# A graph attention layer on eight cores: scores on VectorE only, a first maximum over 20 tiles, p tables in PSUM

## The chip, the cores and the metric

The kernel runs on all 8 cores of one Trainium2 chip (two dies of four cores). Each core computes 1024 of the 8192 output rows and needs nothing from the others. The metric is the device time in microseconds of the slowest core. The engines are PE (TensorE: matmuls, with PEld for its weight loads), DVE (VectorE), ACT (ScalarE), POOL (GpSimd) and SP (SyncE, which here issues all DMA).

## The reference, cut to what matters

```python
Wh = h @ W_w.T                                   # h: 8192 x 128
si = Wh @ a1
sj = Wh @ a2
e = si[:, None] + sj[None, :]
e = jnp.where(e >= 0, e, 0.2 * e)
e_masked = jnp.where(adj == 0, -1e9, e)          # adj: 8192 x 8192 int32, 0 or 1
alpha = jax.nn.softmax(e_masked, axis=1)
agg = alpha @ Wh                                 # (rows with no neighbour: 0; every row has itself)
elu = jnp.where(agg > 0, agg, jnp.expm1(agg))
return _layer_norm(h + elu, gamma, beta)
```

## The kernel before, in words

A core has its 1024 rows as 8 blocks of 128 (OWN = 8) and goes over the 8192 columns in 64 tiles of 128 (NT). x is rotated so that the core's own rows are tiles 0 to 7. A tile's adjacency is turned on the host: 128 columns on the partitions, 1024 own rows along the free dimension, int32, 512 KB; it lies in a ring of 20 buffers (BUFS). x stays resident in `x_sb`, with one free column per tile.

The softmax is split into factors, so that no 1024-wide exponential is needed in each tile. With s the score of a column (x times v2 = W'a2), si that of a row and M a maximum of s, the weight of a pair is the larger of two products: up to a factor of the row it is max(p(row), g(column)) times q(column), where p = exp(-0.8 max(si + M, 0)), g = exp(0.8 (s - M)) and q = exp(0.2 (s - M)). DVE makes max(p, g) and masks it by a minimum with the adjacency taken as unsigned integer (`weights`, one instruction of 128x1024 for each tile). ACT scales the tile of x by q (`scale_tile`). PE multiplies the weights of each block (stationary) with the scaled x and its q column (`product`, 128x129, float32, two instructions in the trace for each), and adds all 64 tiles up in PSUM (`acc`). The weights lie in a ring of 12 (SLOTS), so DVE can be 12 tiles ahead of PE.

M would need all scores first. So there are two stages: stage 0 takes M over the first FIRST = 12 tiles, stage 1 over all 64. Between them, `acc` is multiplied by a factor for each row (`shrink`; ACT, 8 instructions, L441), which PE awaits block by block at tile FIRST.

Opening: PE computes v1 and v2 (into `work`); it turns the own rows, computes their scores spread over all partitions (L310, si_ps) and, by 8 small matmuls, as columns (L313, si_cols); then comes the turn of the column maximum (L249). DVE scores groups 0 to 2 (12 tiles; one instruction of 128x128 with a sum for each, L463) and takes the maximum (`part_max`, `whole_max`: maximum, `gap`, half of `rise`), and then scores group 3. Groups 4 to 7 (32 tiles) are multiplied on POOL, 8 tiles in one instruction (L635), and summed up on ACT (L382). DVE scores groups 8 and 9 ahead of tile 7 (LATE_AT); the second maximum comes ahead of tile 9 (TOP_AT), in PE's order of instructions and in DVE's. The first stage's p table is in SBUF (`p_first`), the second's in PSUM (`si_ps`).

The order of loads is a list on SP's queue (LOADS): x0 x1 x2 a0 a1 x3 a2 x4 ..., then only adjacency; the load of tile t waits for the weights of tile t - 20.

End: for all but the last ENDS = 8 tiles PE goes tile by tile; the last 8 tiles are done block by block (`end_block`), so that the blocks are complete one after another. A part (PARTS) is two blocks. For each part ACT takes the sums out of PSUM, PE turns them and multiplies by W' (`turn`, `project`), ACT makes exp and relu of the projection (L405, L411), and DVE joins them with x and normalises: denominator, two adds, statistics, variance, `centre` and, after POOL's power for 1/sqrt (L617), `scale` (L568). SP stores the part. The turn and projection of a part are put between later blocks.

Of the kernel before, what the change touches and what calls it, by code (L numbers as in the profile page):

```python
# [14 lines left out]
P = 128  # L15
# [15 lines left out]
ENDS = 8  # L31

FIRST = 12
STAGES = [(0, FIRST), (FIRST, NT)]

GROUPS = [(0, 4), (4, 4), (8, 4), (12, 8), (20, 8), (28, 8), (36, 8), (44, 8), (52, 8), (60, 4)]
XB = 8
POOL_GROUPS = (4, 5, 6, 7)
EARLY_GROUPS = (0, 1, 2)
CHAIN_GROUP = 3  # L40
LATE_GROUPS = (8, 9)
LATE_AT = 7
TOP_AT = 9

LOADS = ["x0", "x1", "x2", "a0", "a1", "x3", "a2", "x4", "a3", "x5", "a4", "x6", "a5", "x7", "a6", "a7", "x8", "x9"]
LOADS += [f"a{t}" for t in range(8, 24)] + ["tail"] + [f"a{t}" for t in range(24, NT)]

PARTS = [(0, 2), (2, 4), (4, 6), (6, 8)]


def stage_of(t):

    return 0 if t < FIRST else 1


def gat_kernel(nc, x_flat, adj_t, w, w_t, a_cols, gamma, beta, out):

    ctx = ExitStack()
    with ctx:  # L59
# [13 lines left out]
        products = sb("products", [P, 2, XB, D])  # L73
        junk = sb("junk", [P, 2, XB, D])
        sums = sb("sums", [P, OWN, DB])
        agg, work = (sb(name, [P, OWN, D]) for name in ("agg", "work"))
        xt_own = sb("xt_own", [P, ROWS])
        p_first = sb("p_first", [P, ROWS])
# [6 lines left out]
        zeros = sb("zeros", [P, 2 * DB], BF16)  # L85
# [23 lines left out]
        num_t = xt_own[:, :].rearrange("p (b k) -> p b k", k=D)  # L109
        v1_wide, v2_row = (work[:, n, :] for n in range(2))  # L110
        v_ps, max_ps = misc_ps[:, 0:2 * D], misc_ps[:, 2 * D:3 * D]
        own_ps = (acc[:, 0, :], acc[:, 1, :])

        turn_ps = [misc_ps[:, :], acc[:, 0, :], misc_ps[:, :], acc[:, 0, :]]
        proj_ps = [col_ps[:, :], acc[:, 1, :], col_ps[:, :], acc[:, 1, :]]
# [8 lines left out]
        own_turned = sem("own_turned")  # L124
        own_ready = sem("own_ready")
        si_done = sem("si_done")
        cols_done = sem("cols_done")
        cols_ready = sem("cols_ready")
        product_ready = sem("product_ready")
        score_dve = sem("score_dve")  # L130
        score_act = sem("score_act")
# [4 lines left out]
        rise_act = sem("rise_act")  # L136
        rise_dve = sem("rise_dve")
# [35 lines left out]
        def acc_of(b):  # L173

            return acc[:, b // 2, b % 2 * DB:(b % 2 + 1) * DB]
# [158 lines left out]
        def _(act):  # L334
# [90 lines left out]
            for t in range(4):  # L425
                scale_tile(t)
# [260 lines left out]
```

## Time and profile before

| | |
|---|---|
| median of 3 runs (lowest, highest) | 159.72 us (158.83, 162.08) |
| the profiled execution | 159.42 us |
| its span, slowest core (core 3) | 157.4 us |
| spans of all cores | 155.1 to 157.4 us |
| busy on core 3: PE, DVE, ACT, POOL | 132.6, 110.7, 45.9, 12.9 us |
| read from memory by core 3 | 38.04 MB |

The profiled execution's time is 2.0 us longer than the span of its slowest core, which runs from its first to its last instruction. The profile shows one core at a time; unless said otherwise it is core 3. A line number such as L243 is a line of the kernel before; every product of a tile has L243. "x16" is a count of instructions. An entry in brackets behind an instruction says how long its engine had been idle and which instruction released it. The granted clock of TensorE is given as a share of 2.4 GHz.

### The profile page before, as it was taken

Reading aid. Unit: us, or ns where it says so; the run is one execution under the profiler, and the core shown is the slowest. Engines: PE = TensorE matmul, PEld = TensorE weight load, DVE = VectorE, ACT = ScalarE, POOL = GpSimd, SP = SyncE. Lnnn points to the kernel's source line nnn. Section 1 sums busy time; section 2 is a strip of 40 time slices with the busy share of each in tenths; the row PEclk is TensorE's granted clock in tenths of the full one; section 3 lists DMA queues with packets and bytes.
Section 4 is the critical chain, followed back from the end, with each engine's and each line's share of the span. In section 5 each row is a group of like instructions: output and inputs, shape, how many; then the busy total and the mean of one; then the engine's idle time right before and its main releaser. Section 6 shows DMA issues by size and latency. Waiting matters only on the chain.

```text
span 157.4 us, 2820 instructions; the slowest of 8 cores (155.1 to 157.4 us)
## 1 busy us (share of the span) xinstructions
PE 132.6 (84%) x1088; PEld 127.7 (81%) x1088; DVE 110.7 (70%) x194; ACT 45.9 (29%) x180; POOL 12.9 (8%) x16
## 2 busy tenths in 40 slices
PE   0799109799949799999999999999999999999700
PEld 0549009699949799999999999999999999999600
DVE  0430999999299999867797887888786820047793
ACT  3210999910070899930000000000000000144520
POOL 2000557300000000000000000000000000001111
PEclk9999999999999999999999999999999999999995
DMA  3999999999999989999999999999999500001111
GB/s 41 243 297 320 312 331 315 329 335 316 341 355 332 316 174 301 342 235 312 330 342 350 340 331 334 334 347 347 319 282 316 184 0 4 0 0 33 33 35 33
DMA packets 12477, 38.75 MB, mean 246 GB/s; under 512 B 1456, under 2 KB 2992, under 8 KB 12464
## 3 DMA queue, kind: packets, MB, share of 16 engines
q1 hardware_dynamic: 12464, 38.57, 76.7%
q8 instruction: 8, 0.13, 0.4%
q14 instruction: 5, 0.04, 0.1%
HBM read 38.04 MB, written 0.52 MB: 245 GB/s over the span
## 4 chain that ended last, share of the span: by engine, by line
PE 78%; DVE 10%; issue 4%; DMA 3%; ACT 1%; SPq 1%; POOLq 0%; POOL 0%; DVEq 0%; ACTq 0%
PE acc L243 71%; DVE wgt L496 7%; DMA x_sb<-x_flat 3%; PE si_ps L310 2%; PE col_ps L313 2%; DVE junk L463 1%; DVE agg L484 1%; PE acc L303 1%; PE col_ps L288 1%; PE misc_ps L249 1%; POOLq L59 0%; POOL rstd L617 0%; ACT work L405 0%; ACT acc L441 0%; DVE top L478 0%
## 5 line engine op out<-in xcount | busy, mean ns | idle before, releaser
L243 PE MATMUL acc<-x_sb,wgt 128*128 128x129 f32 x896 | 102.0, 275 | 3.4 <-DVE wgt L496 2.5
L243 PEld LDWEIGHTS acc<-x_sb,wgt 128*128 128x128 f32 x896 | 100.9, 192 | 3.9 <-DVE wgt L496 2.9
L496 DVE SCALAR_TENSOR_TENSOR wgt<-si_ps,g_cols,adj_sb 128x1024 f32<-128x1024 f32 x52 | 65.6, 1282 | 12.7 <-DMA adj_sb<-adj_t 11.6
L243 PE MATMUL acc<-own_scaled,wgt 128*128 128x129 f32 x128 | 16.7, 296 | 7.9 <-DVE wgt L496 7.9
L243 PEld LDWEIGHTS acc<-own_scaled,wgt 128*128 128x128 f32 x128 | 16.2, 209 | 8.8 <-ACT own_scaled L373 7.3
L390 ACT COPY sums<-acc 128x258 f32<-128x258 f32 x4 | 1.5, 374 | 70.8 <-PE acc L243 70.8
L496 DVE SCALAR_TENSOR_TENSOR wgt<-p_first,g_cols,adj_sb 128x1024 f32<-128x1024 f32 (+1 forms) x13 | 20.5, 1625 | 0.1
L373 ACT ACTIVATE x_sb<-x_sb,q_cols 128x128 f32<-128x128 f32 x56 | 16.8, 413 | 0.0
L463 DVE CUSTOM_DVE_ANT_0 junk<-x_sb,work 128x128 f32<-128x128 f32 x32 | 9.1, 345 | 6.3 <-ACT work L415 5.8
L617 POOL TENSOR_TENSOR rstd<-var_eps,minus_half 128x2 f32<-128x2 f32 x4 | 2.9, 724 | 122.7 <-DVE var_eps L552 122.7
L635 POOL TENSOR_TENSOR products<-x_sb,work 128x1024 f32<-128x1024 f32 x4 | 9.0, 2257 | 18.2 <-DMA x_sb<-x_flat 18.2
L382 ACT ACTIVATE products<-products 128x128 f32<-128x128 f32 x32 | 9.4, 294 | 0.5 <-POOL products L635 0.4
L478 DVE TENSOR_REDUCE top<-misc_ps 128x1 f32<-128x128 f32 x2 | 0.6, 292 | 9.3 <-PE misc_ps L249 9.3
L515 DVE TENSOR_SCALAR den<-sums 128x2 f32<-128x2 f32 x4 | 0.6, 162 | 8.4 <-ACT sums L390 8.4
L382 ACT ACTIVATION_READ_ACCUMULATOR products<-products 128x1 f32 x32 | 6.0, 186 | 0.0
L524 DVE SCALAR_TENSOR_TENSOR work<-work,x_sb 128x256 f32<-128x256 f32 x4 | 1.7, 426 | 5.9 <-ACT work L405 5.8
L336 ACT ACTIVATE agg<-si_ps,top 128x512 f32<-128x512 f32 x2 | 1.4, 688 | 12.2 <-DVE top L478 12.2
L313 PEld LDWEIGHTS col_ps<-work,xt_own 128*128 128x128 f32 x16 | 3.7, 334 | 1.0 <-issue 1.0
L293 PE MATMUL misc_ps<-w_sb,a_sb 128*128 128x128 f32 x2 | 0.8, 502 | 4.3 <-DMA w_sb<-w 4.3
L293 PEld LDWEIGHTS misc_ps<-w_sb,a_sb 128*128 128x128 f32 x2 | 0.5, 312 | 4.3 <-DMA w_sb<-w 4.3
L310 PE MATMUL si_ps<-xt_own,work 128*128 128x512 f32 x4 | 3.6, 1061 | 0.0
L441 ACT ACTIVATE acc<-acc,shrink 128x129 f32<-128x129 f32 x8 | 2.2, 357 | 4.4 <-PE acc L243 4.4
(59 smaller groups left out, 54.8 us busy)
## 6 DMA issues: line engine op xcount, KB each, us to landing
adj_sb<-adj_t SPq DMA_DIRECT2D x64, 512.0 KB, 18.7
x_sb<-x_flat SPq DMA_DIRECT2D x6, 516.0 KB, 14.1
x_sb<-x_flat SPq DMA_DIRECT2D x4, 258.0 KB, 5.3
out<-work SPq DMA_DIRECT2D x4, 128.0 KB, 1.9
w_sb<-w SPq DMA_DIRECT2D x1, 64.0 KB, 3.0
wt_sb<-w_t SPq DMA_DIRECT2D x1, 64.0 KB, 17.3
gamma_sb<-gamma SPq DMA_DIRECT2D x1, 64.0 KB, 17.1
beta_sb<-beta SPq DMA_DIRECT2D x1, 64.0 KB, 17.7
```

Source lines behind the costliest of these rows:

```text
L243: return nc.tensor.matmul(acc_of(b), wgt[:, t % SLOTS, b * P:(b + 1) * P], table_of(t), start=False, stop=t == NT - 1, skip_group_check=True)
L249: nc.tensor.matmul(max_ps, top[:, 2 * s:2 * s + 1].broadcast_to([P, P]), ident[:, :], start=True, stop=True).then_inc(max_done, 1)
L310: nc.tensor.matmul(si_ps[:, halves(h)], v1_wide, xt_own[:, halves(h)], start=True, stop=True).then_inc(si_done, 1)
L313: mm = nc.tensor.matmul(col_ps[:, b:b + 1], xt_own[:, b * P:(b + 1) * P], v1_wide[:, 0:1], start=True, stop=True)
L373: nc.scalar.activation(table_of(t)[:, 0:D], x_sb[:, t, 0:D], ACT.Copy, scale=q_cols[:, t:t + 1]).then_inc(scaled, 1)
L382: ins = nc.scalar.activation(products[:, i % 2, k, :], products[:, i % 2, k, :], ACT.Copy, accum_out=s_cols[:, first + k:first + k + 1])
L441: nc.scalar.activation(acc_of(b), acc_of(b), ACT.Copy, scale=shrink[:, 1, b:b + 1]).then_inc(rescaled, 1)
L463: ins = nc.vector.tensor_tensor_reduce(junk[:, i % 2, k, :], x_sb[:, first + k, 0:D], v2_row, 1.0, 0.0, ALU.mult, ALU.add, s_cols[:, first ...
L496: return nc.vector.scalar_tensor_tensor(out=wgt[:, t % SLOTS, part], in0=(p_first, si_ps)[s][:, part], scalar=g_cols[:, t:t + 1], in1=adj_ ...
L524: nc.vector.scalar_tensor_tensor(out=work[:, b0:b1, :], in0=work[:, b0:b1, :], scalar=1.0, in1=x_sb[:, b0:b1, 0:D], op0=ALU.min, op1=ALU.a ...
L617: nc.gpsimd.tensor_tensor(rstd[:, b0:b1], var_eps[:, b0:b1], minus_half[:, b0:b1], ALU.pow).then_inc(rstd_ready, 1)
L635: nc.gpsimd.tensor_tensor(products[:, i % 2, :, :], x_sb[:, first:first + count, 0:D], v2_wide, ALU.mult).then_inc(product_ready, 1)
```

## The change

- FIRST is 20. All x groups have 4 tiles. SP loads x0 to x4, a0, x5, a1, x6, and then one x group ahead of each second adjacency tile, until all 16 are in.
- All scores are on DVE: groups 0 to 4 ahead of the first maximum, 5 and 6 around it, and one group after each odd tile from 1 to 17. POOL's products and ACT's sums are gone. The second maximum is ahead of tile 19.
- The own-row scores are 8 DVE instructions that give columns (`own_score`). PE spreads each column over all partitions by a matmul with the identity (`spread`), into `p_one`; ACT copies them to `si_sb`. PE's turning of own rows and the matmuls of L310 and L313 are gone. Both halves of `rise` are on DVE.
- The p tables of both stages are in PSUM (`p_one`, `p_two`). A part's sums are in a bank of their own, up to 3 blocks.
- PE computes products of zeros in the opening (`warm`: 7, 4, 2, 2 and 10 of 387 columns), whose results `clear` overwrites.
- The last 6 tiles are done by block, not 8. Parts have 3, 2, 2 and 1 blocks; the turn of part 2 stands behind the last block. For parts 0 and 1 POOL does the normalisation (`normalise`, 3 instructions for each block) in line with its powers.

```diff
-ENDS = 8
-
-FIRST = 12
+ENDS = 6
+
+FIRST = 20
...
+def loads_of():
+
+    order = [f"x{n}" for n in range(FIRST_GROUPS)] + ["a0", f"x{FIRST_GROUPS}", "a1", f"x{FIRST_GROUPS + 1}"]
+    for t in range(2, NT):
+        n = LATE_FROM + (t - 2) // 2
+        if t % 2 == 0 and n < len(GROUPS):
+            order.append(f"x{n}")
+        order.append(f"a{t}")
+        if t == 30:
+            order.append("tail")
+    return order
...
+PARTS = [(0, 3), (3, 5), (5, 7), (7, 8)]
+BY_POOL = (0, 1)
...
         acc = ps("acc", [P, BANKS, 512])
-        si_ps = ps("si_ps", [P, ROWS])
-        misc_ps = ps("misc_ps", [P, 512])
-        col_ps = ps("col_ps", [P, 512])
+        p_one = ps("p_one", [P, ROWS])
+        p_two = ps("p_two", [P, ROWS])
...
+            def warm(count):
+
+                for n in range(count):
+                    nc.tensor.matmul(acc[:, n % BANKS, 0:3 * DB], zeros[:, 0:P], zeros[:, :], start=True, stop=True,
+                                     skip_group_check=True)
+
+            def spread(h):
+
+                pe.wait_ge(si_scored, h + 1)
+                for b in range(h * OWN // 2, (h + 1) * OWN // 2):
+                    mm = nc.tensor.matmul(p_one[:, b * P:(b + 1) * P], si_cols[:, b:b + 1].broadcast_to([P, P]),
+                                          ident[:, :], start=True, stop=True)
+                mm.then_inc(si_wide, 1)
...
-                        pe.wait_ge(rescaled, b + 2)
+                    if t == FIRST:
+
+                        pe.wait_ge(rescaled, PARTS[part_of(b)][1])
                     mm = product(t, b)
...
+            pe.wait_ge(consts_ready, 3)
+            warm(7)
             pe.wait_ge(w_loaded, 16 * 2)
...
+            for n in range(2):
+                mm = nc.tensor.matmul(v_ps[:, n * D:(n + 1) * D], a_sb[:, n:n + 1].broadcast_to([P, P]), w_sb[:, :],
                                       start=True, stop=True)
...
+            mm.then_inc(v_done, 1)
+            warm(4)
+            spread(0)
+            warm(2)
+            spread(1)
+            warm(2)
             column_max(0)
+            warm(10)
             clear()
             for t in range(NT - ENDS):
...
-            for b in range(OWN):
+            for b in range(4):
                 end_block(b)
-                if b >= 2:
-                    (turn, project)[b % 2](b // 2 - 1)
+            turn(0)
+            end_block(4)
+            project(0)
+            end_block(5)
+            turn(1)
+            end_block(6)
+            project(1)
+            end_block(7)
+            turn(2)
             turn(3)
+            project(2)
             project(3)
...
             def p_half(s, h):
-                p_out = p_first if s == 0 else si_ps
-
-                act.wait_ge((rise_act, rise_dve)[h], s + 1)
-                nc.scalar.activation(p_out[:, halves(h)], rise[:, halves(h)], ACT.Exp,
+
+                act.wait_ge(rise_ready, 2 * s + h + 1)
+                nc.scalar.activation((p_one, p_two)[s][:, halves(h)], rise[:, halves(h)], ACT.Exp,
                                      scale=SLOPE - 1.0).then_inc(p_ready, 1)
 
             def factors(s):
                 t0, t1 = STAGES[s]
 
-                act.wait_ge(top_ready, s + 1)
-                act.wait_ge(si_done, 2)
-                rise_half(s, 0)
                 act.wait_ge(gap_ready, s + 1)
                 nc.scalar.activation(g_cols[:, t0:t1], gap[:, t0:t1], ACT.Exp,
                                      scale=1.0 - SLOPE).then_inc(g_ready, 1)
+                nc.scalar.activation(q_cols[:, t0:t1], gap[:, t0:t1], ACT.Exp, scale=SLOPE).then_inc(q_ready, 1)
                 p_half(s, 0)
                 p_half(s, 1)
-                nc.scalar.activation(q_cols[:, t0:t1], gap[:, t0:t1], ACT.Exp, scale=SLOPE).then_inc(q_ready, 1)
...
+            nc.scalar.copy(work[:, 0:2, :].rearrange("p n k -> p (n k)"), v_ps).then_inc(v_ready, 1)
             for h in range(2):
...
+                act.wait_ge(si_wide, h + 1)
+                nc.scalar.copy(si_sb[:, halves(h)], p_one[:, halves(h)]).then_inc(si_kept, 1)
...
-            for t in range(4):
+            for t in range(FIRST):
                 scale_tile(t)
-            for i in range(len(POOL_GROUPS)):
-                accumulate(i)
-                for t in range(4 + 2 * i, 6 + 2 * i):
-                    scale_tile(t)
...
-            for k in range(len(PARTS)):
-                take_turned(k)
-                if k + 1 < len(PARTS):
-                    take_sums(k + 1)
+            take_turned(0)
+            take_sums(1)
+            exponential(0)
+            positive(0)
+            take_turned(1)
+            take_sums(2)
+            exponential(1)
+            positive(1)
+            take_sums(3)
+            take_turned(2)
+            take_turned(3)
+            for k in (2, 3):
                 exponential(k)
                 positive(k)
...
+            def own_score(h):
+
+                dve.wait_ge(x_loaded[h], 16)
+                for k in range(XB):
+                    b = h * XB + k
+                    ins = nc.vector.tensor_tensor_reduce(junk[:, 2 + h, k, :], x_sb[:, b, 0:D], v1_row, 1.0, 0.0,
+                                                         ALU.mult, ALU.add, si_cols[:, b:b + 1])
+                ins.then_inc(si_scored, 1)
...
-                dve.wait_ge(si_done, 2)
-                nc.vector.tensor_scalar(rise[:, halves(1)], si_ps[:, halves(1)], top[:, 2 * s + 1:2 * s + 2], 0.0,
-                                        ALU.add, ALU.max).then_inc(rise_dve, 1)
+                for h in range(2):
+                    dve.wait_ge(si_kept, h + 1)
+                    nc.vector.tensor_scalar(rise[:, halves(h)], si_sb[:, halves(h)], top[:, 2 * s + 1:2 * s + 2], 0.0,
+                                            ALU.add, ALU.max).then_inc(rise_ready, 1)
...
-                return nc.vector.scalar_tensor_tensor(out=wgt[:, t % SLOTS, part], in0=(p_first, si_ps)[s][:, part],
+                return nc.vector.scalar_tensor_tensor(out=wgt[:, t % SLOTS, part], in0=(p_one, p_two)[s][:, part],
...
-            for i, n in enumerate(EARLY_GROUPS):
-                score(n, i)
-            part_max(0, len(EARLY_GROUPS))
+            for n in range(FIRST_GROUPS):
+                if n < 2:
+                    own_score(n)
+                score(n)
+            part_max(0)
+            score(FIRST_GROUPS)
             whole_max(0)
-            score(CHAIN_GROUP, 3)
+            score(FIRST_GROUPS + 1)
...
+                if t % 2 == 1 and t <= LAST_SCORED:
+                    score(LATE_FROM + t // 2)
+                if t == LAST_SCORED:
+                    part_max(1)
...
                 invert(k)
-                if k > 0:
+                if k - 1 >= len(BY_POOL):
                     scale(k - 1)
-                for step in (add_exponential, add_positive, statistics, moments, variance, centre):
+                for step in (add_exponential, add_positive, statistics, moments, variance):
                     step(k)
+                if k not in BY_POOL:
+                    centre(k)
             scale(len(PARTS) - 1)
...
+            def normalise(k):
+                b0, b1 = PARTS[k]
+
+                pool.wait_ge(rstd_ready, k + 1)
+                for b in range(b0, b1):
+                    nc.gpsimd.tensor_scalar(work[:, b, :], agg[:, b, :], mean_var[:, b, 0:1], rstd[:, b:b + 1],
+                                            ALU.subtract, ALU.mult).then_inc(normal, 1)
+                for row, before, after in ((gamma_sb, normal, stretched), (beta_sb, stretched, out_ready)):
+                    for b in range(b0, b1):
+                        pool.wait_ge(before, b + 1)
+                        nc.gpsimd.tensor_tensor(work[:, b, :], work[:, b, :], row[:, :],
+                                                ALU.mult if row is gamma_sb else ALU.add).then_inc(after, 1)
...
+            pool.wait_ge(tail_loaded, 16 * 3)
             for k in range(len(PARTS)):
                 deviation(k)
+                if k in BY_POOL:
+                    normalise(k)
```

## Rows read from the trace of the kernel before

**Rows 1.** The cores: span, mean granted TensorE clock.

```profile
core 3: 157.4 us, clock 0.987
...
core 7: 155.1 us, clock 0.965
```

**Rows 2.** The page, first part, core 3: busy us, share of the span.

```profile
PE 132.6 (84%) x1088; PEld 127.7 (81%) x1088; DVE 110.7 (70%) x194; ACT 45.9 (29%) x180; POOL 12.9 (8%) x16
```

**Rows 3.** The chain that ended last, core 3: start us, us, what.

```profile
30.10 12.77 PE acc L243 x112
...
42.87 0.24 PE misc_ps L249 x2
...
45.61 2.05 PE acc L243 x16
...
51.63 0.61 ACT acc L441 x2
...
52.38 84.37 PE acc L243 x752
```

**Rows 4.** The same chain on core 7.

```profile
50.04 84.37 PE acc L243 x752
```

**Rows 5.** Timeline of the opening, core 3: start, us, engine, what [idle before].

```profile
1.18 0.29 POOL L622 TENSOR_SCALAR_AFFINE_SELECT ident<-ident 128x128 f32<-128x128 f32 x1 [0.24 <-POOL ident L620]
...
5.83 0.29 DVE L463 CUSTOM_DVE_ANT_0 junk<-x_sb,work 128x128 f32<-128x128 f32 x1 [5.83 <-ACT work L415]
...
6.04 0.29 DVE L463 CUSTOM_DVE_ANT_0 junk<-x_sb,work 128x128 f32<-128x128 f32 x1
...
8.11 3.62 PE L310 MATMUL si_ps<-xt_own,work 128*128 128x512 f32 x4
...
11.52 3.41 PE L313 MATMUL col_ps<-work,xt_own 128*128 128x1 f32 x16
...
14.80 0.77 PE L249 MATMUL misc_ps<-ident,top 128*128 128x128 f32 x2
...
17.03 2.23 POOL L635 TENSOR_TENSOR products<-x_sb,work 128x1024 f32<-128x1024 f32 x1 [15.25 <-DMA x_sb<-x_flat]
...
17.16 2.25 DVE L463 CUSTOM_DVE_ANT_0 junk<-x_sb,work 128x128 f32<-128x128 f32 x1
...
23.28 5.75 PE L243 MATMUL acc<-own_scaled,wgt 128*128 128x129 f32 x32 [6.85 <-DVE wgt L496]
```

**Rows 6.** The page, costliest groups, core 3: busy us, mean ns, idle before.

```profile
L496 DVE SCALAR_TENSOR_TENSOR wgt<-p_first,g_cols,adj_sb 128x1024 f32<-128x1024 f32 (+1 forms) x13 | 20.5, 1625 | 0.1
...
L617 POOL TENSOR_TENSOR rstd<-var_eps,minus_half 128x2 f32<-128x2 f32 x4 | 2.9, 724 | 122.7 <-DVE var_eps L552 122.7
```

**Rows 7.** Timeline of VectorE, core 3, behind the second stage's start.

```profile
48.76 8.43 DVE L496 SCALAR_TENSOR_TENSOR wgt<-si_ps,g_cols,adj_sb 128x1024 f32<-128x1024 f32 x7
...
66.34 2.61 DVE L496 SCALAR_TENSOR_TENSOR wgt<-si_ps,g_cols,adj_sb 128x1024 f32<-128x1024 f32 x2 [0.54 <-DMA adj_sb<-adj_t]
```

**Rows 8.** The page, core 3: GB/s in 40 slices of the span.

```profile
GB/s 41 243 297 320 312 331 315 329 335 316 341 355 332 316 174 301 342 235 312 330 342 350 340 331 334 334 347 347 319 282 316 184 0 4 0 0 33 33 35 33
```

**Rows 9.** The page, DMA issues: KB each, us from issue to landing.

```profile
adj_sb<-adj_t SPq DMA_DIRECT2D x64, 512.0 KB, 18.7
...
x_sb<-x_flat SPq DMA_DIRECT2D x4, 258.0 KB, 5.3
```

**Rows 10.** Timeline of the end, core 3.

```profile
145.28 1.95 PE L243 MATMUL acc<-x_sb,wgt 128*128 128x129 f32 x16
...
147.72 0.62 ACT L405 ACTIVATE work<-col_ps,rden 128x128 f32<-128x128 f32 x2
...
150.71 0.16 DVE L515 TENSOR_SCALAR den<-sums 128x2 f32<-128x2 f32 x1
...
154.56 0.61 DVE L568 SCALAR_TENSOR_TENSOR work<-work,rstd,beta_sb 128x128 f32<-128x128 f32 x2 [0.32 <-POOL rstd L617]
```

**Rows 11.** Core 0, one stretch: us, busy of each engine, PEclk, DMA, GB/s.

```profile
44.00:56.00 12.00, 11.16 (x84) 10.99 (x84) 12.00 (x11) 6.30 (x24) 0.00 (x0) 0.86 1.00 335
```

More of the change, by code:

```diff
@@ L30, with part_of @@
 SLOTS = 12
-ENDS = 8
-FIRST = 12
+ENDS = 6
+FIRST = 20
 STAGES = [(0, FIRST), (FIRST, NT)]
[L36 to L48, printed above, removed]
+XB = 4
+GROUPS = [(t, XB) for t in range(0, NT, XB)]
+FIRST_GROUPS = FIRST // XB
+CHAIN_GROUPS = 2
+LATE_FROM = FIRST_GROUPS + CHAIN_GROUPS
+LAST_SCORED = 2 * (len(GROUPS) - LATE_FROM) - 1
+TOP_AT = FIRST - 1
+def loads_of():
[10 more added lines that the diff above has]
+BY_POOL = (0, 1)
 def stage_of(t):
     return 0 if t < FIRST else 1
+def part_of(b):
+    return next(k for k, (b0, b1) in enumerate(PARTS) if b < b1)
 def gat_kernel(nc, x_flat, adj_t, w, w_t, a_cols, gamma, beta, out):
@@ L103, in gat_kernel @@
         acc = ps("acc", [P, BANKS, 512])
-        si_ps = ps("si_ps", [P, ROWS])
-        misc_ps = ps("misc_ps", [P, 512])
-        col_ps = ps("col_ps", [P, 512])
+        p_one = ps("p_one", [P, ROWS])
+        p_two = ps("p_two", [P, ROWS])
         rise = agg[:, :, :].rearrange("p b k -> p (b k)")
[L109 to L115, printed above, removed]
+        v1_row, v2_row = (work[:, n, :] for n in range(2))
+        v_ps, max_ps = p_two[:, 0:2 * D], p_two[:, 512:512 + P]
+        turn_ps = [(p_one, p_two)[k % 2][:, 0:512] for k in range(len(PARTS))]
+        proj_ps = [(p_one, p_two)[k % 2][:, 512:1024] for k in range(len(PARTS))]
         w_loaded = sem("w_loaded")
@@ L218, in _ @@
             sp.dma_start(w_sb[:, :], w).then_inc(w_loaded, 16)
-            for load in LOADS:
+            for load in loads_of():
                 if load == "tail":
@@ L374, in scale_tile @@
                                      scale=q_cols[:, t:t + 1]).then_inc(scaled, 1)
-            def accumulate(i):
-                n = POOL_GROUPS[i]
-                first, count = GROUPS[n]
-                act.wait_ge(product_ready, i + 1)
-                for k in range(count):
-                    ins = nc.scalar.activation(products[:, i % 2, k, :], products[:, i % 2, k, :], ACT.Copy,
-                                               accum_out=s_cols[:, first + k:first + k + 1])
-                ins.then_inc(score_act, 1)
             def take_sums(k):
@@ L581, in _ @@
                 dve.wait_ge(p_ready, h + 1)
[L582 removed]
+                weights(0, halves(h)).then_inc(half_ready, 1)
             dve.wait_ge(half_ready, 2)
@@ L585, in _ @@
             for t in range(1, NT):
-                if t == LATE_AT:
-                    for i, n in enumerate(LATE_GROUPS):
-                        score(n, len(EARLY_GROUPS) + 1 + i)
-                    dve.wait_ge(score_act, len(POOL_GROUPS))
-                    part_max(1, len(EARLY_GROUPS) + 1 + len(LATE_GROUPS))
                 if t == TOP_AT:
```

114 lines of the change are left out of this document (35 added, 79 removed).

## The prediction

> **What bounds the kernel now.** I read the cores first: spans of 155.1 to 157.4 us, core 3 the longest although its granted clock is the highest, so the clock does not order the cores [rows 1]. The profiled execution took 159.42 us, 2.0 more than core 3's span; the median of the runs is 159.72, so sums made against 159.42 stand for both. The page says which engine is full: PE 84%, VectorE 70% [rows 2]. The chain shows where. From 52.38 us on core 3 the chain is PE alone, 752 matmul instructions in 84.37 us, 0.1122 us each; a tile has 16 (two for each of 8 blocks), so 1.795 us [rows 3]. Core 7 has the same 84.37 us from 50.04 on [rows 4]. Everything before that stretch costs its full length, and nothing inside it can be gained without fewer matmuls. Ahead of it 12 tiles have been done, 21.5 us of PE work, so core 3 loses 30.8 us in the opening and core 7 28.5 us.
>
> The timeline says how [rows 5]. On core 3 the own-row scores (3.62 us) and their columns (3.41 us) hold PE until 14.9 us, and the column maximum, which needs nothing of them, runs only behind them, at 14.80. Then one VectorE score takes 2.25 us, where its neighbours take 0.28, beside GpSimd's first product of 2.23 us (there are four). PE's first product is at 23.28, and its next long run begins only at 30.10 [rows 3]. The tables of the first stage take 20.5 us for 12 tiles [rows 6]; later, back to back, a table takes 8.43 / 7 = 1.20 us [rows 7].
>
> The second limit is the memory. The slices (3.935 us each) show a mean of 323 GB/s from slice 16 to 31 [rows 8]. A tile of adjacency is 0.524 MB [rows 9], so 1.62 us, below PE's 1.795; with the x that rides along a tile costs more.
>
> **The change, part by part.**
>
> *Products on GpSimd and accumulations on ScalarE go.* 32 scores move to VectorE at 0.213 us from one start to the next [rows 5]: 6.8 us, and 8 own-row scores are new, 1.7 us. What goes is the blocking: VectorE's 13 first-stage tables took 20.5 us for 12 tiles; at 1.20 it is 14.4, and 2.0 on the one score: 8.1 us [rows 5 to 7]. So VectorE's sum is about even, but it has 9 of the 16 groups behind the first tile, where they can be spread. The Trainium skill, "SBUF — State Buffer", section "Who interferes with whom", says that a VectorE instruction with two SBUF inputs and a GpSimd instruction that reads SBUF exclude each other for their whole length; the long score agrees, and by it the tables' 6.1 us would go by the p table's move to PSUM alone.
>
> *Opening.* v arrives when it did, at 5.8 us [rows 5]. VectorE then has 20 + 8 scores, 28 x 0.213 = 6.0, and a maximum of 0.17: 12.0. PE's maximum is no longer behind the own-row work: about 12.5. But VectorE first scores x5, which is queued behind a0. Bytes up to x5: 0.065 + 6 x 0.264 + 0.524 = 2.17 MB. A transfer lands after its bytes were moved: x4 of before, 3.49 MB down the queue, was waited for until 17.03, when the slices had moved 3.95 (0.46 MB late, 1.4 us), and tile 26, 18.65 MB down, until 66.34, when they had moved 19.48 (0.83 MB late, 2.5 us) [rows 5, 7 to 9]. So x5 lands near 12.7 and its group ends at 13.6. Then maximum 0.3, gap 0.25, two rise halves of at most 0.66 each (half of a 1024-wide table is 0.6), giving 15.4; group 6 runs to 16.4 (x6 lands about 15.3). ScalarE, behind the halves: two exponentials of 0.6, two joins, one scaled tile: 16.9. PE's first product comes at about 17, against 23.28. The zero products (25, and 4 to clear, of 387 columns; a column a cycle, 0.16 us at 2.4 GHz or 0.32 at 1.2, is my estimate) lie in waits for w, for the scores and for tile 0; the ten behind the maximum and the clear end by 17 even at the low level. Without that cover they cost up to 2 us of start, which the next step absorbs.
>
> *First stage, 20 tiles.* In this queue two adjacency tiles and one x group, 1.31 MB, stand for each two tiles: 4.0 us at 325 GB/s, 2.0 us a tile. VectorE needs 2 x 1.20 + 4 x 0.213 + 0.1 = 3.35 us for the two, PE 3.6. So the loads set the pace here, and PE's start only matters if later than about 19 us. Bytes up to tile 19: 0.065 + 4.227 + 20 x 0.524 = 14.8 MB, moved by 49.8 us by the slices [rows 8], landed 1.4 to 2.5 us later: 51.8, and tile 18 at 50.2. Table 18 is ready at 51.5, PE ends it at 53.3. Then the second maximum stands between tiles 18 and 19, as it stood between 8 and 9: column maximum 0.25, maximum 0.3, gap 0.25, halves 0.7 to 1.3 and table 1.2, about 2.9 us, against 2.74 in the chain now (42.87 to 45.61) [rows 3]. PE ends tile 19 at 58.2. The rescale lets PE go after three blocks, not two: 0.8 + 0.27 = 1.0 [rows 3]. Tile 20 starts at 59.2; in the kernel before it started at 52.38 + 8 x 1.795 = 66.7 on core 3, 64.4 on core 7. Gain 7.5 on core 3.
>
> *Rest of the products.* 44 x 1.795 = 79.0. The last table must be there when PE has done tile 57, at 127.4. The last load: 23.3 MB behind tile 19, at 323 GB/s 72 us, so 124, table at 125.2. Six tiles by block, not eight, move this deadline 3.6 us later; it is needed here, with 2.2 us to spare. The ring of 20 buffers, which caused the hole of 174 GB/s near 57 us [rows 8], no longer delays loads, as VectorE keeps up. Turns and projections that still lie between blocks: five blocks of three instructions, 15 x 0.112 = 1.7. Last product at 59.2 + 79.0 + 1.7 = 139.9, against 147.23.
>
> *Tail.* Now 155.17 - 147.23 = 7.9 us to VectorE's last write, and 2.2 for the store [rows 10]. After: the turn and projection of part 2 come behind the last product, so its exponentials start 1.3 us after it (turns, a copy, a projection), not 0.5 as at 147.72 (+0.8); the last part has one block (4.46 us from its denominator at 150.71 to the end now; one block less of each of its operations saves about 1.0). So 7.7, if GpSimd keeps up. It now normalises five blocks with 15 operations of 128 elements in line ahead of the power of part 2. Its queue is served in order. Counted from the last product's end: part 0's projection ends at -4.7 (three blocks of 12 instructions, one turn and one projection lie behind it), its variance, as an estimate from the steps of three blocks, 3.6 later, at -1.1, its power at -0.4; then come 15 operations of c each and two powers of 0.72: part 2's power is done at 1.04 + 15c. Its variance is there at 1.6 + 2.6 = 4.2, so it could be done at 4.9. The slip is 15c - 3.8. Bounds of c: the product row scaled by elements, 2.23 / 8 = 0.28, slip 0.4; the power's 0.72 for two elements, slip 7.0 [rows 5, 6]. I take 0.40, nearer the product row, which is the same kind: slip 2.2. The same section of the skill speaks against this step: part 1's and 2's two adds have two SBUF inputs, and by it each could wait for one GpSimd operation, up to 1.6 us more, 155.2 in all where the sum here has 153.6.
>
> End of span: 139.9 + 7.7 + slip 2.2 + store 2.2 = 152.0, less 0.4 for a store of one block (between 0 and 1): 151.6; with 2.0 around it 153.6 us.
>
> **Rivals.**
> - *GpSimd holds the end.* If an operation costs c = 0.96 (the power's 0.72 and the 0.24 for which a GpSimd operation waits for the one before it [rows 5, 6]), the slip is 10.6, 8.4 more than taken: 162.0, slower. It decides from c = 0.81. For it: the power row; against it: the product row and the 0.29 of a 128-wide select [rows 5]. With c = 0.72 it is 158.4.
> - *The clock falls in the gaps.* Core 0 has 0.86 of the granted clock from 44 to 56 us, behind its maximum stall: 12 x 0.14 / 0.5 = 3.4 us at 1.2 GHz, 1.7 us lost [rows 11]. Here PE waits for loads in most tiles of the first stage and 2.9 us at the maximum. Two such spells, one behind tile 19, cost up to 3: 156.6. The Trainium skill, "TensorE: Matmul & The Clock Gate", Part 1, says that the half rate is the default and activity releases it; by it the zero products help the opening and the waits of the first stage give this rival's 156.6. Against it: core 3 has 0.987 in the mean with the longest waits of all [rows 1].
> - *The loads are the end.* At 305 GB/s, the mean of slices 17 to 20 (235, 312, 330, 342 [rows 8]), tile 19 lands 2.8 us later, and the last load, at 131, ends 2.2 us behind PE's need: 158.6; half of that lag is 156.1. Against it: the mean of 323.
> - *The opening does not shrink* (late x5, cold own-row spread): start at 21 instead of 17 costs 2 us: 155.6, inside the range.
>
> **Chances.** Forecast 0.66 (150.5 to 156), clock 0.12, loads 0.12, GpSimd 0.10 (half of it beyond 159.7). Range 150.3 to 158.0: from c = 0.28 and a landing 1 us earlier, to both middle rivals. A measurement tells about 2% from no change; the bounds are 156.5 and 162.9. Faster 0.79, same 0.15, slower 0.06.
>
> **What would show it.** First product at 17 us; no GpSimd work before the tail and no VectorE table above 1.3 us; short waits of VectorE for adjacency through tiles 1 to 18; one stall near 53 to 56; then 704 instructions at 0.112 us without a wait from 59 us; last product near 140; in the tail the power of part 2 waiting for GpSimd's own queue. I am wrong if tile 20 starts after 62 (first stage), if PE waits near 127 (loads), or if the tail is over 13 us (GpSimd).

## The result, and the profile after

The changed kernel takes 162.8 us (median of 4 runs, 162.34 to 163.51), the kernel before 159.84 (158.83 to 162.08): ratio 1.021 [1.014, 1.028]. The forecast was 153.6 with a range of 150.3 to 158.0 and a chance of 0.79 for faster by over 2%. The time lies outside the range, and on the other side. In some executions of a kernel, as in the one of 162.08 us, the cores of one die show a lower clock and take longer; all ratios and intervals here leave such executions out.

The cores first. The slowest is core 2; the profiled execution took 162.34 us, 1.8 more than its span. Line numbers in the rows below are those of the kernel that was profiled. Compare [rows 1].

```profile
core 0: 157.8 us, clock 0.963
...
core 2: 160.5 us, clock 0.942
```

The page of core 2: engines, clock and GB/s in 40 slices (4.01 us each), and costliest groups. Compare [rows 2, 6, 8, 9].

```profile
PE 135.2 (84%) x1101; PEld 128.4 (80%) x1101; DVE 109.9 (68%) x266; ACT 34.7 (22%) x112; POOL 12.7 (8%) x27
...
PEclk9999999999999995699999999999999999999555
...
GB/s 33 222 301 285 332 332 316 304 312 335 316 283 311 358 316 327 347 156 278 362 317 286 316 347 338 319 290 314 324 348 335 155 4 0 0 4 2 49 33 49
...
L506 DVE SCALAR_TENSOR_TENSOR wgt<-p_one,g_cols,adj_sb 128x1024 f32<-128x1024 f32 (+1 forms) x21 | 25.4, 1231 | 5.3 <-DMA adj_sb<-adj_t 5.0
...
L638 POOL TENSOR_SCALAR work<-agg,mean_var,rstd 128x128 f32<-128x128 f32 x5 | 4.1, 831 | 0.2
...
x_sb<-x_flat SPq DMA_DIRECT2D x16, 258.0 KB, 11.5
```

What was planned is there: no first-stage table above 1.3 us, and no GpSimd work between the constants of the opening (1.1 us) and the tail. But the clock has a dip from 60 to 68 us, the transfers still have a hole (156 GB/s, 68 to 72 us), and POOL is busy with instructions of 0.83 us for 128 elements.

The chain of core 2 around the second maximum (start us, us, what). Compare [rows 3].

```profile
52.82 1.30 DVE wgt L506
...
54.16 2.05 PE acc L265 x16
56.21 0.24 PE p_two L271 x2
...
56.47 0.30 DVE top L487
...
56.95 0.88 DVE agg L494 x2
57.83 1.21 DVE wgt L506
...
59.08 2.98 PE acc L265 x16
...
62.14 0.87 ACT acc L434 x3
...
63.14 75.28 PE acc L265 x656
```

The table of tile 18 starts at 52.82 and is ready at 54.1 (forecast 51.5). Tile 19 takes 2.98 us, where 16 instructions elsewhere take 1.8. The steady stretch begins at 63.14 (forecast 59.2) and costs 0.1148 us an instruction, not 0.1122, because it begins at the low clock, 0.50 of full speed (busy of each engine in 6 us, the last three columns PEclk, DMA share and GB/s):

```profile
60.00:66.00 6.00, 4.89 (x24) 4.62 (x23) 6.00 (x6) 4.60 (x18) 0.00 (x0) 0.50 1.00 339
```

The tail of core 2, from the timeline; the last product ends at 145.4. Compare [rows 10].

```profile
147.84 1.71 POOL L643 TENSOR_TENSOR work<-work,gamma_sb 128x128 f32<-128x128 f32 x3
...
149.51 1.27 POOL L643 TENSOR_TENSOR work<-work,beta_sb 128x128 f32<-128x128 f32 x3
...
150.00 0.39 DVE L562 TENSOR_SCALAR var_eps<-mean_var 128x2 f32<-128x2 f32 x1
150.31 0.89 DVE L568 SCALAR_TENSOR_TENSOR work<-agg,mean_var,gamma_sb 128x128 f32<-128x128 f32 x2
...
151.62 1.58 POOL L638 TENSOR_SCALAR work<-agg,mean_var,rstd 128x128 f32<-128x128 f32 x2
...
154.81 0.72 POOL L630 TENSOR_TENSOR rstd<-var_eps,minus_half 128x2 f32<-128x2 f32 x1
155.56 0.62 DVE L578 SCALAR_TENSOR_TENSOR work<-work,rstd,beta_sb 128x128 f32<-128x128 f32 x2 [4.11 <-POOL rstd L630]
```

Part 2's variance is there by 150.4, its power begins at 154.81: 4.4 us in GpSimd's queue, with VectorE idle for 4.11.

Two points cut the run into parts that can be compared between kernels: the end of the last product (the last PE group of `acc` in the timeline, start plus duration) and the rest of the span behind it, here called the tail. "Tile 20" is the start of the first product behind the rescale. From the profile of each kernel, all 8 cores:

| kernel | tile 20 | last product, median (latest) | tail |
|---|---|---|---|
| before | | 145.6 (147.2) | 10.2 |
| after | 61.2 to 63.7 | 144.1 (145.4) | 15.05 |
| no GpSimd normalisation | 60.5 to 62.2 | 141.3 (143.9) | 12.1 |
| x in loads of 8 tiles | 60.8 to 62.6 | 143.0 (145.4) | 14.95 |
| maximum one tile earlier | 57.9 to 59.3 | 140.2 (142.2) | 15.0 |
| both | 57.7 to 59.8 | 139.9 (140.9) | 12.1 |
| both, 8 tiles by block | 57.8 to 58.7 | 145.6 (146.4) | 10.7 |
| both, small constants last | 57.7 to 59.3 | 139.1 (139.8) | 12.1 |
| before, maximum earlier | | 143.2 (145.5) | 10.2 |

A tail is the same on all cores of a kernel within 0.3 us; the last product is not. Against before, the change won 1.5 us at the median last product and lost 4.85 behind it.

### The profile page after: what moved, and what is told of

Read it like the earlier page. It is cut to its first block, busy times and chain, and to the rows that moved or that the text cites. A ratio compares the mean times of both kernels' runs of the same rounds, so it can differ in the third digit from the quotient of the medians.

```text
span 160.5 us, 2869 instructions; the slowest of 8 cores (157.8 to 160.5 us)
## 1 busy us (share of the span) xinstructions
PE 135.2 (84%) x1101; PEld 128.4 (80%) x1101; DVE 109.9 (68%) x266; ACT 34.7 (22%) x112; POOL 12.7 (8%) x27
## 4 chain that ended last, share of the span: by engine, by line
PE 52%; SPq 20%; DMA 11%; POOL 7%; DVE 4%; issue 3%; ACT 2%; POOLq 0%; DVEq 0%; ACTq 0%
PE acc L265 51%; SPq L215 13%; DMA adj_sb<-adj_t 11%; SPq L208 7%; POOL work L643 3%; POOL work L638 3%; DVE wgt L506 2%; POOL rstd L630 1%; ACT work L405 1%; DVE agg L494 1%; ACT acc L434 1%; ACT agg L411 0%; PE p_one L310 0%; DVE stats L551 0%; POOLq L75 0%
## 5 line engine op out<-in xcount | busy, mean ns | idle before, releaser
L265 PE MATMUL acc<-x_sb,wgt 128*128 128x129 f32 x896 | 105.6, 280 | 5.8 <-DVE wgt L506 4.6
L506 DVE SCALAR_TENSOR_TENSOR wgt<-p_two,g_cols,adj_sb 128x1024 f32<-128x1024 f32 x44 | 55.6, 1283 | 13.7 <-DMA adj_sb<-adj_t 13.5
L506 DVE SCALAR_TENSOR_TENSOR wgt<-p_one,g_cols,adj_sb 128x1024 f32<-128x1024 f32 (+1 forms) x21 | 25.4, 1231 | 5.3 <-DMA adj_sb<-adj_t 5.0
L473 DVE CUSTOM_DVE_ANT_0 junk<-x_sb,work 128x128 f32<-128x128 f32 x64 | 14.5, 288 | 0.1
L630 POOL TENSOR_TENSOR rstd<-var_eps,minus_half 128x2 f32<-128x2 f32 (+2 forms) x4 | 3.0, 739 | 144.5 <-DVE var_eps L562 144.5
L253 PE MATMUL acc<-zeros 128*128 128x387 bf16 x25 | 7.1, 432 | 1.9 <-POOL zeros L651 1.9
L461 DVE CUSTOM_DVE_ANT_0 junk<-x_sb,work 128x128 f32<-128x128 f32 x8 | 1.9, 289 | 7.7 <-ACT work L415 7.7
L473 DVE DVE_READ_ACCUMULATOR2_ANT s_cols<- 128x1 f32 x64 | 5.4, 84 | 0.0
L260 PEld LDWEIGHTS p_one<-ident,si_cols 128*128 128x128 f32 x16 | 3.5, 310 | 1.0 <-DVE si_cols L461 0.8
L638 POOL TENSOR_SCALAR work<-agg,mean_var,rstd 128x128 f32<-128x128 f32 x5 | 4.1, 831 | 0.2
L260 PE MATMUL p_one<-ident,si_cols 128*128 128x128 f32 x16 | 3.6, 401 | 0.1
## 6 DMA issues: line engine op xcount, KB each, us to landing
x_sb<-x_flat SPq DMA_DIRECT2D x16, 258.0 KB, 11.5
out<-work SPq DMA_DIRECT2D x2, 128.0 KB, 1.8
wt_sb<-w_t SPq DMA_DIRECT2D x1, 64.0 KB, 18.4
```

The lines of the kernel that those rows point to most:

```text
L253: nc.tensor.matmul(acc[:, n % BANKS, 0:3 * DB], zeros[:, 0:P], zeros[:, :], start=True, stop=True, skip_group_check=True)
L260: mm = nc.tensor.matmul(p_one[:, b * P:(b + 1) * P], si_cols[:, b:b + 1].broadcast_to([P, P]), ident[:, :], start=True, stop=True)
L265: return nc.tensor.matmul(acc_of(b), wgt[:, t % SLOTS, b * P:(b + 1) * P], table_of(t), start=False, stop=t == NT - 1, skip_group_check=True)
L461: ins = nc.vector.tensor_tensor_reduce(junk[:, 2 + h, k, :], x_sb[:, b, 0:D], v1_row, 1.0, 0.0, ALU.mult, ALU.add, si_cols[:, b:b + 1])
L473: ins = nc.vector.tensor_tensor_reduce(junk[:, n % 2, k, :], x_sb[:, t, 0:D], v2_row, 1.0, 0.0, ALU.mult, ALU.add, s_cols[:, t:t + 1])
L506: return nc.vector.scalar_tensor_tensor(out=wgt[:, t % SLOTS, part], in0=(p_one, p_two)[s][:, part], scalar=g_cols[:, t:t + 1], in1=adj_sb ...
```

## The experiments

Intervals are 95%. Kernels of one group below ran on one chip, beside the kernel before; each group had another chip, and the changed kernel itself was not run again. Kernels of different groups are therefore compared by their ratios to the kernel before.

**First group.** GpSimd's part in the tail is given back to VectorE.

```diff
-BY_POOL = (0, 1)
+BY_POOL = ()
...
-                if k - 1 >= len(BY_POOL):
+                if k > 0:
                     scale(k - 1)
```

> The changed kernel with GpSimd's normalisation back on VectorE (its parts 0 and 1 are centred and scaled like the others); all else is kept. Theory A (GpSimd's 15 operations, 8.7 us in its queue, hold the power of part 2): the tail from the last product to the end of the span falls from 15.1 to between 10 and 11.5 us, the last product stays at 143 to 145.4, and the time falls by 3.5 to 5 us, to about 158.5. Rival (the turn and projection of part 2 behind the last block set the tail): less than 1.5 us.

Measured 158.41 us, 0.995 [0.991, 0.999]: 2.6% less than 1.021. The tail is 12.1 us against 15.05. The stall in the middle stays, with its slow tile, as the chain of core 7 shows:

```profile
57.58 3.17 PE acc L265 x16
```

So GpSimd's instructions cost 2.95 us of tail. The rest of the 2.6% (about 1.2 us) lies ahead of the tail, where this edit changes nothing: the last product came at 141.3 us in the median, not at the expected 143 to 145.4. On this chip the table of tile 18 was ready at 52.3 to 52.7 us on all cores (53.1 to 54.5 in the changed kernel), and tile 19 was slow on three cores, not six. That part can't be put down to the edit. The tail missed its expectation too, 12.1 us for 10 to 11.5; why it does not come down to 10.2 is taken up below.

Next, x from tile 28 in loads of 8 tiles.

```diff
+XLOADS = [(t, 4) for t in range(0, 28, 4)] + [(28, 8), (36, 8), (44, 8), (52, 8), (60, 4)]
...
-                first, count = GROUPS[n]
+                first, count = XLOADS[n]
```

> The changed kernel with x from tile 28 on loaded 8 tiles at a time (4128 bytes a partition) instead of 4 (2064 bytes), one such load ahead of each fourth adjacency tile. Theory B (the smaller pieces of x cost the DMA engines time): the rate over the first 48 us rises from 281 to 287 GB/s by about half of what it lost against 295, to 288 or more, and the table of tile 18 starts about 1 us earlier. Rival (the rate fell for another reason, the smaller pieces being free): rate and time as in the changed kernel, within 1 us.

Measured 161.32 us, 1.014 [1.007, 1.022]. Busy of each engine in the first 48 us, core 7, the last three columns PEclk, DMA share and GB/s, without the edit (the kernel above, same chip):

```profile
0.00:48.00 48.00, 40.97 (x307) 35.28 (x307) 37.21 (x159) 10.49 (x30) 1.11 (x8) 1.00 0.92 291
```

The same stretch and core with x in loads of 8 tiles:

```profile
0.00:48.00 48.00, 39.11 (x302) 34.26 (x303) 37.14 (x159) 10.49 (x30) 1.10 (x8) 1.00 0.93 295
```

All cores: 290 to 294 without, 295 to 297 with. The rate rises by 1.5%, but tile 20 starts no earlier (60.8 us at best, against 60.5). The last product is no earlier either (143.0 us against 141.3 in the median), with tile 19 slow on six cores, not three. A mechanism that is real and buys nothing here.

Next, PE's column maximum one tile earlier. VectorE's part was already between the tables of tiles 18 and 19; PE now does its two instructions before tile 18's products, not behind them.

```diff
-                if t == TOP_AT:
+                if t == TOP_AT - 1:
                     column_max(1)
```

> The changed kernel with PE's second column maximum one tile earlier in its queue (ahead of tile 18, whose scores are all there, instead of ahead of tile 19); VectorE's part stays where it is. Theory C (VectorE waits for a maximum that stands behind a tile that PE has not begun, and PE then waits for VectorE): the stall ahead of tile 19 falls from 2.9 us to about 1, the clock does not fall behind it, and tile 20 starts 2 to 4 us earlier; time 2 to 4.5 us less, about 159. Rival (the loads set tile 20 anyway): no change over 0.7 us.

Measured 158.81 us, 0.999 [0.994, 1.003]. PE's timeline on core 6, tile 19, and then the last table:

```profile
54.71 2.05 PE L265 MATMUL acc<-x_sb,wgt 128*128 128x129 f32 x16 [0.41 <-DVE wgt L506]
57.87 4.37 PE L265 MATMUL acc<-x_sb,wgt 128*128 128x129 f32 x37 [1.11 <-ACT acc L434]
...
127.90 2.47 PE L265 MATMUL acc<-x_sb,wgt 128*128 128x129 f32 x14 [1.89 <-DVE wgt L506]
```

The stall falls from 2.65 us to at most 0.9, tile 19 takes 2.05 us on all cores, and tile 20 starts 2.2 us earlier than on the same chip without the edit (58.6 against 60.8 in the median), some 4 us earlier than in the changed kernel. On core 6 1.9 us of it is given back at the last table, and the clock falls behind that wait as well: the next 48 instructions take 7.27 us there, and 5.63 on the four other cores that wait 0.4 to 1.3 us. The loads are close behind.

Both edits together:

> The edits of the first and the third kernel together. If the tail and the stall are independent terms of the sum, the gains add: 6 to 9 us less than the changed kernel, 154 to 157. Rival: with the stall gone the last load decides (PE then waits near tile 58), and less than two thirds of the sum of the two gains is seen.

Measured 155.39 us, 0.977 [0.969, 0.984]. Singly they gave -4.1 and -3.6 us of 159 against 1.021; together -7.1. Within what the intervals allow (about 1 us each) they add up. On this chip alone, the second edit is worth 3.0 us with the first in place (158.4 to 155.4).

**Second group**, all starting from both edits. The small constants of the tail (three loads of 64 KB) go from behind tile 30 to behind tile 63.

```diff
-        if t == 30:
+        if t == NT - 1:
             order.append("tail")
```

> The kernel with both edits (no normalisation on GpSimd, maximum one tile earlier), and the three small loads of W', gamma and beta issued behind the last adjacency tile instead of ahead of tile 31. Theory D (the hole of 156 to 183 GB/s near 70 us, 174 near 57 us in the kernel before, is the landing of these small loads, and with the stall gone the last load decides the end of the tiled products): no slice between 60 and 110 us below 240 GB/s, the last table ready 1.5 to 2 us earlier, PE's wait near 126 us gone; time 1 to 2 us below that kernel's, ratio to the kernel before 0.964 to 0.971. Rival (the hole comes from loads that wait for a free buffer of the ring, as I forecast): the hole stays and the ratio is 0.9765 within 0.005.

Measured 153.51 us, 0.968 [0.964, 0.973]. The page's slices on core 7 (3.80 us each):

```profile
GB/s 32 244 271 336 304 336 328 344 316 351 322 285 305 365 319 331 352 342 323 339 331 358 271 327 318 328 356 338 332 311 376 242 35 0 0 0 0 58 35 52
```

The chain of the same core:

```profile
59.26 73.49 PE acc L265 x656
```

The hole near 70 us is gone, and PE goes from tile 20 to the end of block 2 without a wait, 0.112 us an instruction. The last table is ready at 123.5 to 124.2 us on all cores, against 126.8 to 128.2 with both edits alone. Most of these 3.4 us buy nothing, since PE had waited only 0 to 1.2 us: the last product is 0.8 us earlier in the median, and the intervals of the two ratios overlap. In the changed kernel the small loads are issued at 53.0 us and land 18.4 later, at 71.4: inside the hole. In the kernel before the first is issued at 41.0 and lands 17.3 later, at 58.3, inside its hole (55 to 59 us). The hole is absent in all four kernels that load them last, one of them the kernel before. So the hole is theirs, and not the work of the ring of 20 buffers, as I had it. The DMA engines are not idle in it: from 66 to 72 us of the changed kernel they are busy 0.89 of the time or more on every core and move 197 to 246 GB/s. Why three loads of 64 KB hold up a core's transfers for 4 us was not tried.

> The kernel with both edits, without the 25 products of zeros in the opening. If the loads set the pace of the first stage, PE's start and its clock in the opening do not matter until it starts later than 19 us: the first product shifts by less than 1.5 us, tile 18 is begun at the same time within 0.5 us, and the time is the same within 0.7 us. Rival (PE then runs its first tiles at 1.2 GHz, 3.6 us each, and does not catch up): 2 us or more longer.

(The zero products were taken out, but for the four that clear the sums.) Measured 154.5 us, 0.972 [0.969, 0.976], against 0.977 for the same kernel with them: no gain from them is seen. The granted clock of the first 48 us is 0.93 without them on seven cores and 0.96 to 1.00 with them, but PE waits for loads there at either level. The first product starts at 16.6 to 17.3 us without them and with them.

> The kernel with both edits, with the last 8 tiles by block instead of 6. If the last load has become the limit, the table of tile 63 is needed 3.6 us earlier, PE waits that much longer for it at tile 56, and the time rises by 2.5 to 3.6 us, ratio about 0.995. Rival (PE sets the end and the last load has time to spare): less than 1 us longer.

(ENDS is 8.) Measured 159.88 us, 1.006 [1.001, 1.010]. PE's timeline on core 4:

```profile
127.96 2.30 PE L265 MATMUL acc<-x_sb,wgt 128*128 128x129 f32 x9 [5.06 <-DVE wgt L506]
```

PE waits 4.1 to 5.1 us for the last table, where it waited 0 to 1.2: the deadline moved by about the forecast's 3.6. The clock falls behind this wait on all eight cores (64 instructions take 9.05 to 9.79 us, not 7.2), which the expectation did not have. The last product is 5.7 us later. But the tail is only 10.7 us, 1.4 less, so the time rises by 3% where 2 was expected.

> The kernel before with one edit: PE's second column maximum ahead of tile 8 instead of tile 9 in its queue. Theory C for this kernel: the stall of 2.5 to 2.7 us at tile 9 falls to about 0.8, PE sets everything behind it, and the time falls by 1.5 to 2.5 us, ratio 0.984 to 0.991. Rival (another wait takes its place, table 10 or the rescaling): within 0.5 us of the kernel before.

Measured 156.75 us, 0.986 [0.979, 0.992]. The edit of one line, without anything of the change, is worth 2.3 us in the kernel before: the last product comes 2.4 us earlier, and the tail stays.

**Third group**, first with GpSimd normalising part 0 only:

> The changed kernel with the column maximum ahead of tile 18 and with GpSimd normalising part 0 only (9 operations, not 15). Theory A (GpSimd's queue holds the power of part 2): in the changed kernel 15 operations of 0.58 us delayed that power by 4.6 us; with 9 of them the queue is free at about 1.04 + 9 x 0.58 = 6.3 us less one power and with part 1's work given back to VectorE, so a slip of 1 to 2 us is left: ratio 0.98 to 0.99, between 0.9765 (no such operation) and 0.9986 (15 of them). Rival (VectorE, relieved of three blocks, gains what GpSimd costs): 0.975 or below.

Only one of its four times can be compared, 157.2 us beside 158.3, so there is no interval; it would be 0.993, where 0.98 to 0.99 was expected. The tail is 14.0 us on all cores. The slip has another form: the power of part 1 waits behind part 0's nine instructions, and VectorE's first `scale` waits for it. So 0, 9 and 15 instructions give tails of 12.1, 14.0 and 15.05.

> The best version so far (no GpSimd normalisation, maximum ahead of tile 18, small constants loaded last; 0.968) with x from tile 28 on in loads of 8 tiles. Theory E (loads of 4 tiles of x cost 4% of the rate in the first 48 us): the table of tile 18 comes about 1 us earlier, ratio 0.962. Rival (PE and the clock set the rest, so an earlier table is lost in a longer wait elsewhere): 0.968.

Measured 153.33 us, 0.967 [0.962, 0.973]: no gain over 0.968, as the rival said, though the first 48 us run at 293 to 297 GB/s, not 288 to 292.

> The same best version with the first stage's p table in SBUF instead of PSUM, the one part of the change not yet tried. GpSimd does nothing in the first stage. Theory F (the tables were slow only beside GpSimd's products): tables keep 1.20 us each, ratio 0.968, and the move to PSUM brings nothing by itself. Rival (a table with p in SBUF is slower by itself, by more than a tenth): 20 tables at over 1.3 us each, which still hide behind the loads at 2.2 us a tile, but lengthen the stretch from the last load to the last table; ratio 0.970 to 0.975.

Measured 153.81 us, 0.972 [0.964, 0.979]. The page's group of first-stage tables:

```profile
L507 DVE SCALAR_TENSOR_TENSOR wgt<-p_first,g_cols,adj_sb 128x1024 f32<-128x1024 f32 (+1 forms) x21 | 25.5, 1230 | 4.7 <-DMA adj_sb<-adj_t 4.4
```

1230 ns with p in SBUF, 1231 with p in PSUM in the changed kernel. The tables had been slow beside GpSimd's products only; once those are gone the move to PSUM does nothing that these times show.

> The kernel before with two small edits: the column maximum one tile earlier, and the small constants of the tail loaded behind all adjacency. The first alone gave 0.986. Theory D (the small loads' landing costs 4 to 5 us of transfer, which the last tables then miss): PE's wait of 2.4 us for the table near 129 us goes, ratio 0.970 to 0.975. Rival (the last loads keep the end through their own pace): 0.986. If it comes to 0.97, the whole change of scores and stages is worth nothing beyond these two edits.

Measured 156.62 us, 0.987 [0.979, 0.995], no better than the first edit alone. PE's wait at the last table is gone (on all cores), but only two had shown one, 2.4 and 0.6 us. So the rest of the change is worth something: the same two edits give 0.987 on the old kernel and 0.968 on the new one without GpSimd's normalisation. Its last product is 3.6 us earlier (139.1 against 142.8) and its tail 1.9 longer. How much of the 3.6 is the opening, the stages or the six tiles by block was not taken apart.

## Why the prediction was wrong

The sum had 151.6 us of span, core 2 has 160.5: 8.9 us. Three steps failed in it: the loads of the first stage (2.6), the products behind the second maximum, which the sum took at the full clock (2.8), and the price of a GpSimd instruction (3.0). The last 0.5 lies in the rescale (0.1) and behind the power of part 2 (0.4). Two of its three signs of being wrong showed: tile 20 began after 62, at 63.1, and the tail was over 13 us, at 15.1. The third, a wait of PE near 127, showed on core 0 only (0.8 us, up to 130.2), as PE was late itself. By its steps:

- *Opening, right.* First product at 17.93 (forecast 17), tables at 1.2 us, scores and maximum as counted. But its worth was read off core 3 of before, whose first product at 23.28 and last at 147.23 are the latest of all [rows 5, 10]. Six other cores of before start between 15.96 and 17.56, so the start itself gains nothing there, and the median last product is 145.6. This did not enter the sum, but it made the gain look larger and safer than it was.
- *First stage, failed: +2.6.* Tile 18 was ready at 54.1, not 51.5. The slices of before had given the rate, and I took 325 GB/s; all cores moved 281 to 287 in the first 48 us, 294 to 297 before. The smaller x loads account for some 1.5 points of that 4%. The same list ran at 290 to 294 on another chip, with the table of tile 18 ready at 52.6 on core 7, still 1.1 late. The rest stays open.
- *Second maximum, right in length, wrong in what it does: +1.2 and +1.6.* The stall was 2.65 us idle, and the clock fell behind it. Of the 1.2, 0.25 is no matter of the clock: the first 16 instructions behind a wait take 2.05 us at full clock too [rows 3]. In the changed kernel tile 19 takes 2.05, 2.63, 2.96, 2.05, 3.69, 3.62, 2.67 and 3.63 us on cores 0 to 7 behind that stall; where it is 0.9 or less, in the eight kernels with the earlier maximum and a first stage of 20 tiles, 2.05 on all 64 cores. The stretch behind begins at the low level too: 1.6 us more to the last product. I had this as a rival (the clock falls in the gaps) with 0.12 and 3 us; its size was right. "Core 3 has 0.987 with the longest waits" was weak evidence: it is one core. In the same profile all eight cores have the stall of 2.52 us at the maximum, and behind it 48 instructions take 7.3 us on cores 0, 1 and 5 and 5.9 on the other five, core 3 among them. The Trainium skill, "TensorE: Matmul & The Clock Gate", Part 1, says that the half rate is the default and that activity releases it. The traces agree: the clock falls behind the stall, if not on every core, and in the opening it was 0.96 to 1.00 with the zero products and 0.93 without, where it was worth nothing.
- *Rescale, right* (1.08 us for 1.0).
- *Last table, failed, hidden here.* It was to be ready at 125.2, 2.2 us ahead of PE; it is ready at 128.0 to 130.1, on core 2 at 129.2. PE does not wait there on core 2 only because it is later still. Once tile 20 comes at 58, PE waits up to 1.2 us. The sum left the small constants out of the stream: with them behind everything else the last table is ready at 123.5 to 124.2.
- *GpSimd in the tail, the term of the sum that was mis-sized: +3.0.* The formula held. Fifteen instructions took 5.42 + 3.19 = 8.6 us, c = 0.57 where I took 0.40; 1.04 + 15c puts the end of part 2's power 9.6 us behind the last product, measured 155.53 - 145.4 = 10.1, forecast 4.9 + 2.2 = 7.1. I took c from a product of 1024 elements divided by eight, which hides what an instruction costs by itself: a two-input one has 0.42 to 0.57 us, a one-input one with two columns of scalars 0.83. The select of 0.29 misled as well. Taking the instructions away gives back 2.95 and not 8.6, since VectorE then does their work and reaches part 2's variance 6.2 us behind the last product, not 5.0.
- *VectorE in the tail, failed too, hidden here: 2.6 of 9.5.* Without GpSimd's part the sum says 7.7 + 2.2 - 0.4 = 9.5, and the tail is 12.1. The timeline of VectorE and ScalarE in the kernel with all three edits, core 7, last product at 139.8:

```profile
140.66 0.42 DVE L534 SCALAR_TENSOR_TENSOR work<-work,x_sb 128x256 f32<-128x256 f32 x1
...
142.99 0.16 DVE L525 TENSOR_SCALAR den<-sums 128x2 f32<-128x2 f32 x1
...
143.44 0.63 ACT L405 ACTIVATE work<-p_one,rden 128x128 f32<-128x128 f32 x2 [1.78 <-DVE rden L528]
...
146.44 0.14 DVE L525 TENSOR_SCALAR den<-sums 128x1 f32<-128x1 f32 x1
```

  At the last product's end VectorE has not begun part 1's adds. A part of two blocks takes it 3.45 us (142.99 to 146.44), and PE with six tiles by block delivers two blocks with a turn and a projection in 3.35, behind a first part of three blocks that starts VectorE late. So part 2's exponentials start 3.7 us behind the last product (143.44 - 139.77), not 1.3. In the kernel before PE took 4.2 us for two blocks with their turn and projection, and VectorE had two parts left, not three. Fewer tiles by block buy time for the last load (about 4 us) and give 1.4 back in the tail (12.1 against 10.7).

The exclusion by the Trainium skill, "SBUF — State Buffer", "Who interferes with whom", had been weighed with up to 1.6 us more in the tail. The trace shows less: the two adds take 0.43 and 0.49 us, beside 0.42 and 0.43 without GpSimd; `var_eps` and the two L568 behind it take 0.39 and 0.89 instead of 0.17 and 0.60, and GpSimd's three multiplications beside the adds 1.71 instead of the 1.27 of the next three. In the first stage the runs agree with the rule: 1.6 us a table in the mean with p in SBUF beside GpSimd's products [rows 6], 1.23 us once GpSimd was silent.

The mechanisms were nearly all named, loads, clock and GpSimd each as a rival. They were priced as alternatives with one chance each, but nothing made them exclusive. The range was said to reach to both middle rivals, yet even with half of the loads' lag the two add up to 153.6 + 3.0 + 2.5 = 159.1, beyond its end at 158.0 (and its lower end, from c = 0.28 and a landing 1 us earlier, would be 150.8, not 150.3). At their measured sizes loads, clock and GpSimd alone give 156.2, 156.4 or 156.6 us, all inside the range, and the three together (2.6 + 2.8 + 3.0) 162.0. The profiled execution took 162.34.

## What to carry over

Ask of each rival whether it excludes the others; those that don't are added for the upper end. Before taking a gain from the slowest core, look where its lateness lies and whether the other cores have it. An instruction that PE needs only for a maximum or a turn goes into its queue ahead of the last products that can run meanwhile, and a helper engine is given tail work only if its queue does not also hold something that the critical engine waits for.

## What the runs showed of the hardware

- GpSimd takes 0.83 us for a subtract-and-multiply of 128x128 with two scalar columns, and 0.42 to 0.57 for a two-input instruction of the same size; VectorE takes 0.29 to 0.35 for one with two inputs and a scalar column.
- Behind a PE stall of 2.65 us at the second maximum the clock fell on 15 of 24 cores (three kernels), behind 2.52 us on 3 of 8 in the kernel before, behind 0.9 us or less on none of 64. At the last table it fell behind waits of 1.89 and 1.95 us and not behind one of 2.36: the length of one wait does not settle it. With 8 tiles by block, behind waits of 4 to 5 us, 64 matmul instructions took 9.05 to 9.79 us on all eight cores instead of 7.2.
- Three small loads landing among 512 KB ones leave a hole of 4 us or more; its lowest slice is at 135 to 183 GB/s in seven of the ten profiles that have it, and at 63, 24 and 19 in the other three; which wait it turns into depends on what is late by then.
- x in pieces of 258 KB instead of 516 costs 1.5% of the rate of the first 48 us (290 to 294 GB/s against 295 to 297).
